# A recurrent layer and a cross attention in one kernel: key projection spread over six steps, both outer products on VectorE, and a reordered start of the attention

**Trace summary.** The page is one execution under the profiler, slowest core; times in us unless marked ns, Lnnn a source line. Parts: engine busy times, 40 slices in busy tenths (PEclk is TensorE's granted clock), DMA queues, the critical chain, the costliest instruction groups (busy, mean ns, idle before and its releaser), DMA issues.

```text
span 2843.4 us, 46126 instructions
## 1 busy us (share of the span) xinstructions
PE 2309.0 (81%) x15361; PEld 760.1 (27%) x15361; DVE 2123.1 (75%) x3450; ACT 1648.0 (58%) x3843; POOL 991.7 (35%) x940
## 2 busy tenths in 40 slices
PE   5677777755398888888888888888888888888887
PEld 2333334333122222222222222222222222222221
DVE  2888898884587777777777777777777777777760
ACT  3233323321037777677777767777777677777774
POOL 2522332320524333343443333434333343443301
PEclk8788888876579999999999999999999999999995
DMA  6355565443533333333333333333333333333200
GB/s 209 96 105 113 100 100 115 66 69 54 125 129 103 112 97 105 103 118 96 112 107 112 96 107 108 109 103 110 113 100 104 103 119 95 113 105 114 67 25 5
DMA packets 171285, 287.12 MB, mean 101 GB/s; under 512 B 83477, under 2 KB 110087, under 8 KB 168871
## 3 DMA queue, kind: packets, MB, share of 16 engines
q1 hardware_dynamic: 152224, 195.57, 28.3%
q0 software_dynamic: 12800, 65.81, 7.1%
q10 hardware_dynamic: 6022, 22.78, 2.5%
HBM read 200.03 MB, written 84.07 MB: 100 GB/s over the span
## 4 chain that ended last, share of the span: by engine, by line
PE 53%; ACT 13%; issue 4%; DVE 3%; DMA 0%; ACTq 0%; SPq 0%; POOL 0%; POOLq 0%; DVEq 0%
PE ps_o L1303 21%; PE ps_b L1289 15%; ACT probs L1484 13%; PE ps_m L1206 6%; PE ps_a L1241 4%; DVE mx L1521 2%; PE ps_a L1234 2%; PE ps_m L1261 1%; PE ps_m L1273 1%; PE ps_m L1217 1%; PE ps_m L1268 1%; PE ps_m L1253 0%; DVE kst L1505 0%; DMA k_blocks<-kp 0%; DVE kp L978 0%
## 5 line engine op out<-in xcount | busy, mean ns | idle before, releaser
L1521 DVE TENSOR_REDUCE mx<-ps_a 128x1 f32<-128x482 f32 (+1 forms) x2496 | 1511.8, 652 | 452.0 <-PE ps_a L1241 443.2
L1484 ACT ACTIVATE probs<-ps_b 128x400 f32<-128x400 f32 (+1 forms) x3072 | 1305.4, 510 | 302.4 <-PE ps_b L1289 299.5
L1289 PE MATMUL ps_b<-qst,kst 51*128 51x400 bf16 x3072 | 783.4, 339 | 231.3 <-ACT probs L1484 212.1
L1241 PE MATMUL ps_a<-kst,qst 48*128 48x482 bf16 (+1 forms) x2304 | 718.9, 377 | 20.7 <-DMA kst<-k_blocks 13.6
L1303 PE MATMUL ps_o<-probs,v 128*9 128x400 f32 x6144 | 669.7, 509 | 0.0
L1289 PEld LDWEIGHTS ps_b<-qst,kst 51*128 51x128 bf16 x3072 | 219.1, 94 | 883.8 <-ACT probs L1484 779.9
L1241 PEld LDWEIGHTS ps_a<-kst,qst 48*128 48x128 bf16 x2304 | 177.5, 94 | 213.1 <-DVE mx L1521 162.6
L301 POOL TENSOR_TENSOR x<-x,xn 128x400 f32<-128x400 f32 x80 | 94.3, 1206 | 293.0 <-DVE x L711 293.0
L1206 PE MATMUL ps_m<-ctx_t,wkv 128*128 128x482 f32 x360 | 194.1, 621 | 0.0
L978 POOL CAST max<-rowmax 128x13 bf16<-128x13 f32 x64 | 12.7, 198 | 511.1 <-DVE rowmax L1528 511.1
L1428 ACT ACTIVATE kvt<-ps_m,bkv 128x482 f32<-128x482 f32 (+1 forms) x90 | 59.6, 662 | 216.6 <-PE ps_m L1206 216.6
(11 more groups left out here) (166 smaller groups left out, 2317.2 us busy)
## 6 DMA issues: line engine op xcount, KB each, us to landing
ctx_t<-in_ctx_t POOLq DMA_DIRECT2D x32, 1444.0 KB, 8.0
k_blocks<-kp SPq DMA_DIRECT2D x192, 180.5 KB
kst<-k_blocks SPq DMA_DIRECT2D x128, 270.8 KB
mask<-mp_dram SPq DMA_DIRECT2D x96, 287.7 KB
mp_dram<-mp SPq DMA_DIRECT2D x32, 846.1 KB
vb<-v_dram SPq DMA_DIRECT2D x128, 200.0 KB, 4.5
ctx_t<-in_mask ACTq DMA_DIRECT2D x25, 722.0 KB, 6.1
mask<-in_mask POOLq DMA_DIRECT2D x32, 564.1 KB, 4.9
```

What stands on the lines that cost most here:

```text
L1241: mm = nc.tensor.matmul(dst, qst[i][rows, u % 2, t * P:(t + 1) * P], kst[i][rows, u % 2, s0:s0 + n], start=True, stop=not masked, skip_gro ...
L1289: mm = nc.tensor.matmul(dst[:, 0:QC], kst[i][side, u % 2, keys], qst[i][side, u % 2, :], start=True, stop=not masked, skip_group_check=True)
L1484: nc.scalar.activation(probs[s % 2][0:rows, u, :], ps_b[0:rows, (HK * s + k) % RING, 0:QC], ACT.Exp)\
L1521: nc.vector.tensor_reduce(mx[j][:, tile, chunk:chunk + 1], ps_a[:, step % RING, 0:n], AX, ALU.max)\
```

**Timings so far.**

| what | value |
| --- | --- |
| time, median of three runs | 2835.65 us |
| the profiled execution: time, span | 2845.25 us, 2843.4 us |
| recurrent layer, about | 0 to 700 us |
| first exponential of the attention | 816.69 us |
| TensorE, VectorE, ScalarE, GpSimd busy in 1900 to 2400 us | 440.88, 387.71, 356.78, 195.24 us of 500 |
| VectorE busy in 300 to 400 us and 400 to 500 us | 88.52, 88.52 us of 100 |
| TensorE granted clock in 850 to 2700 us | 1.00 of full speed |
| outer product, median: VectorE, GpSimd | 3.486, 8.582 us |
| one exponential of 128x400, mean; one row maximum | 0.512, 0.652 us |
| first half of one sequence (1505.61 to 1540.99 us) | 35.38 us |

**Computes.**

```python
# layer 0, for each time step; a is the outer product of k and v
a = k_t[:, :, :, None] * v_t[:, :, None, :]
out = einsum('bhk,bhkd->bhd', r_t, u * a + s)
s = a + w_t[:, :, :, None] * s
...
# layer 1
k = encoder_hidden_state @ Wk + bk
v = encoder_hidden_state @ Wv + bv
scores = einsum('bkgld,bksd->bkgls', q, k) * scale + mask
attn = softmax(scores, axis=-1)
out = einsum('bkgls,bksd->bkgld', attn, v) @ Wo + bo
x = layernorm(out + hidden_state) * gamma + beta
```

**Modification.** Four things are changed. In the recurrent layer the second of two outer products moves from GpSimd to VectorE, one pipeline turn later. In the attention's step `weigh` and the small work go from behind the fourth score unit to behind the third, and the key projection, two matmuls in each of steps 1 to 3, becomes one matmul in each of steps 6 to 11; the `scores_a` tiles that stood alone behind those matmuls go beside score units. The other small work gets other steps. The key parts of a later sequence are made and stored later in the sequence, by GpSimd, with each part stored as it is made. At the attention's beginning VectorE makes the first key parts ahead of its fills, GpSimd fills the first two key stacks, and queries are loaded ahead of keys.

```diff
                 if f is not None:
...
-                    if s is not None:
-                        pool.wait_ge(S["xh2_ready"], s * 4 + 4)
-                    outer(pool, nc.gpsimd, f, 1)
...
                 if s is not None:
                     outer(dve, nc.vector, s, 0)
+                    outer(dve, nc.vector, s, 1)
...
-        KV_STEPS, V_STEPS = (1, 2, 3), (9, 10)
-        MAX_STEP, ROWS_STEP, CHANNELS_STEP, PROJECT_STEP = 4, 5, 7, 8
+        KV_STEPS, V_STEPS = (6, 7, 8, 9, 10, 11), (9, 10)
+        MAX_STEP, ROWS_STEP, CHANNELS_STEP, PROJECT_STEP = (5, 4), 1, 3, 4
...
-            if j == 0 and s in KV_STEPS:
-                return (0, 1, 3)
-            if j == 0 and s % 4:
-                return (0, 3)
+            if j == 0:
+                return (0, 1, 2, 3) if s in KV_STEPS else (0, 1)
             return (0, 1, 3) if s % 2 else (0, 1, 2)
...
+        WEIGH_BEHIND = 2
...
                 for s in range(NS):
                     for k in range(HK):
                         scores_b(i, par, n, s, k, masked)
                         if k in maxima_behind(j, s):
                             step_a()
-                        if s == 0 and k == 1 and not (j == 0 and is_at(b, 0)):
-                            weigh(n - 1, par if j else 1 - par, 1 - j, NS - 1)
...
-                    if s >= 1:
-                        if s == 1:
-                            wait(pe, S["o_act"], n)
-                        weigh(n, par, j, s - 1)
-                    if j == 0 and s in KV_STEPS:
-                        chunk = s - KV_STEPS[0]
-                        for c in range(CH):
-                            if more2:
-                                keys_values(b + 2, chunk, c, ps_m, (kv_act, 3 * b + 6 + chunk) if chunk
...
-                            step_a()
...
+                        if k == WEIGH_BEHIND:
+                            if s in TAIL_STEPS[j]:
+                                step_a()
+                            if s >= 1:
+                                if s == 1:
+                                    wait(pe, S["o_act"], n)
+                                weigh(n, par, j, s - 1)
+                            elif not first:
+                                weigh(n - 1, par if j else 1 - par, 1 - j, NS - 1)
+                            beside_weighing(b, par, j, s, n, more, more2, first)
...
+                if j == 0 and s in KV_STEPS and more2:
+                    chunk, c = divmod(s - KV_STEPS[0], CH)
+                    keys_values(b + 2, chunk, c, ps_m, (kv_act, 3 * b + 6 + chunk) if chunk
...
+            def store_keys(b, *which):
+
+                for blk, part in enumerate(K_PART):
+                    if part in which:
+                        pool.dma_start(k_blocks[b, :, blk], kp[:, part, :]).then_inc(S["k_out"], 16)
...
             def k_parts(b, par):
+                src, rest = kvt[par][0:KV * HEAD, :], kr[:, :]
                 pool.wait_ge(S["kv_act"], 3 * b + 3)
-                parts(pool, nc.gpsimd, kp, kvt[par][0:KV * HEAD, :], kr[:, :], "kparts", b + 1)
+                nc.gpsimd.tensor_copy(kp[:, 0, :], src).then_inc(S["kparts_high"], 1)
+                pool.wait_ge(S["kparts_high"], b + 1)
+                nc.gpsimd.tensor_tensor(rest, src, kp[:, 0, :], ALU.subtract).then_inc(S["kparts_rest"], 1)
+                store_keys(b, 0)
...
+                if not is_at(b, B - 1, B - 2):
+                    keys_stored(b + 1)
+                    k_parts(b + 2, par)
...
                 if not is_at(b, B - 1):
                     load_negmax(2 * b + 2, 1 - par, 0)
+                if not is_at(b, B - 1, B - 2):
+                    load_keys(b + 2, par, 0)
...
-            for i in range(2):
-                for p in range(2):
-                    nc.vector.memset(kst[i][p * HALF_P + 32:(p + 1) * HALF_P, :, 0:S2], 1.0).then_inc(S["dve_set"], 1)
-                nc.vector.memset(kst[i][:, :, S2:NS * P], 0.0).then_inc(S["dve_set"], 1)
...
-            mask_flag()
             dve.wait_ge(S["kv_act"], 3)
             parts(dve, nc.vector, kp, kvt[0][0:KV * HEAD, :], kr[:, :], "kparts", 1)
+            mask_flag()
+            for i in (2, 3):
+                for p in range(2):
+                    nc.vector.memset(kst[i][p * HALF_P + 32:(p + 1) * HALF_P, :, 0:S2], 1.0).then_inc(S["dve_set"], 1)
+                nc.vector.memset(kst[i][:, :, S2:NS * P], 0.0).then_inc(S["dve_set"], 1)
```

More of the change, by code:

```diff
@@ L906, in build_attention @@
         K_OUT = 16 * len(K_PART)
-        ONES_SET, KST_SET, MASK_SET, PICK_SET = 3, 9, 15, 8
-        KST01_SET, V1_SET = 6, 10
+        QTAIL_SET, ONES_SET, KST01_SET, MASK_SET, PICK_SET = 4, 7, 13, 15, 8
+        V1_SET, KST23_SET = 4, 10
         V_TILES = [list(range(8)), list(range(8, NS))]
-        KV_STEPS, V_STEPS = (1, 2, 3), (9, 10)
-        MAX_STEP, ROWS_STEP, CHANNELS_STEP, PROJECT_STEP = 4, 5, 7, 8
+        KV_STEPS, V_STEPS = (6, 7, 8, 9, 10, 11), (9, 10)
+        MAX_STEP, ROWS_STEP, CHANNELS_STEP, PROJECT_STEP = (5, 4), 1, 3, 4
         UNIT_HEADS = (0, 2, 1, 3)
-        TAIL_STEPS = (5, 8, 11)
+        TAIL_STEPS = ((0, 2, 5), (5, 8, 11))
         def maxima_behind(j, s):
-            if j == 0 and s in KV_STEPS:
-                return (0, 1, 3)
-            if j == 0 and s % 4:
-                return (0, 3)
+            if j == 0:
+                return (0, 1, 2, 3) if s in KV_STEPS else (0, 1)
             return (0, 1, 3) if s % 2 else (0, 1, 2)
@@ L930, in plan_of_maxima @@
             todo = [[(2 * p + a, t, chunk) for a in range(2) for t in range(TILES) for chunk in range(3)] for p in range(2)]
-            sides = [1 - UNIT_HEADS[k] // 2 for s in range(NS) for k in maxima_behind(j, s)]
-            kv_sides = [1] * (len(todo[1]) - sides.count(1)) + [0] * (len(todo[0]) - sides.count(0))
-            assert len(sides) + len(kv_sides) == STEPA - 3 and len(kv_sides) == (CH * len(KV_STEPS) if j == 0 else 0)
             plan, until = [], []
             for s in range(NS):
-                plan += [todo[1 - UNIT_HEADS[k] // 2].pop(0) for k in maxima_behind(j, s)]
-                if s in TAIL_STEPS:
-                    plan.append((None, TILES, TAIL_STEPS.index(s)))
-                if j == 0 and s in KV_STEPS:
-                    plan += [todo[kv_sides.pop(0)].pop(0) for _ in range(CH)]
+                for k in range(HK):
+                    if k in maxima_behind(j, s):
+                        plan.append(todo[1 - UNIT_HEADS[k] // 2].pop(0))
+                    if k == WEIGH_BEHIND and s in TAIL_STEPS[j]:
+                        plan.append((None, TILES, TAIL_STEPS[j].index(s)))
                 until.append(len(plan))
             return plan, until
+        WEIGH_BEHIND = 2
         PLAN_A, UNTIL_A = zip(*[plan_of_maxima(j) for j in range(2)])
@@ L947, in step_after @@
         def step_after(j, s):
-            return UNTIL_A[j][s] + 1
+            return UNTIL_A[j][s]
         block = ctx.enter_context(nc.Block())
@@ L998, in need, with load_queries @@
                 sp.sem_inc(S["turn"], 1)
[L1000 to L1005, removed]
+            def load_queries(b, par, j):
                 i = slot(par, j, 0)
@@ L1017, in load_stack, with load_keys @@
                           .then_inc(S[f"kst_in{i}"], 16)
+            def load_keys(b, par, j):
+                i = slot(par, j, 0)
                 need(S["k_out"], K_OUT * (b + 1))
@@ L1022, in load_stack @@
                     sp.dma_start(kst[i][to, :, 0:S2], src).then_inc(S[f"kst_in{i}"], 16)
+            def load_stack(b, par, j):
+                load_queries(b, par, j)
+                load_keys(b, par, j)
             def load_negmax(m, par, j):
@@ L1047, in load_mask3 @@
                     sp.dma_start(mask3[i][:, n, :], mp_dram[b, :, n * SUB:(n + 1) * SUB, :]).then_inc(S["mask3_in"], 16)
-            sp.wait_ge(S["dve_set"], KST01_SET)
-            sp.wait_ge(S["kparts_ready"], 1)
+            sp.wait_ge(S["pool_set"], QTAIL_SET)
+            load_queries(0, 0, 0)
+            load_queries(0, 0, 1)
+            sp.wait_ge(S["pool_set"], KST01_SET)
+            load_keys(0, 0, 0)
+            load_keys(0, 0, 1)
+            load_queries(1, 1, 0)
+            sp.wait_ge(S["dve_set"], KST23_SET)
+            load_keys(1, 1, 0)
             sp.wait_ge(S["pool_set"], MASK_SET)
-            store_keys(0)
-            load_stack(0, 0, 0)
-            load_stack(0, 0, 1)
             sp.dma_start(mp_dram[:, :, L:3 * SUB, :].rearrange("b k l s -> (b k) (l s)"),
@@ L1059, in _ @@
             load_mask3(0, 0)
-            sp.wait_ge(S["kparts_ready"], 2)
-            store_keys(1)
-            load_stack(1, 1, 0)
+            load_negmax(0, 0, 0)
             sp.wait_ge(S["mparts_ready"], 2)
             store_mask(1)
-            load_negmax(0, 0, 0)
             def body(b, par):
@@ L1074, in body @@
                 sp.dma_start(x2b[:, :], x2_dram[b]).then_inc(S["x2_in"], 16)
[L1075 to L1079, removed]
                 if not is_at(b, 0):
```

(93 more changed lines are left out.)

**Effect.** Faster: a run takes 2.5% less time than it did.

The changed kernel takes 2767.63 us (median of four runs, 2764.93 to 2771.36) against 2841.2 us before (four runs, 2827.94 to 2846.97): a ratio of 0.9748 with a 95% interval of 0.9708 to 0.9789, 73.6 us less.

A forecast was written before the change was run, and what follows sets the result against it. The prediction took VectorE to bound the recurrent layer and TensorE's order of work to pace the attention. Savings of 30, 66 and 12 us summed to 108 us, about 2728 us; it predicted 2730 us, range 2670 to 2800.

The forecast's parts named there:

- The outer product: Recurrent layer: moving GpSimd's second outer product to VectorE saves 5 us in each of six or seven turns, 30 us.
- The projection: Attention's first half: six steps of 3.1 us, 18.6 us, replace 20.0 us; with smaller items 2.2 us a sequence, 66 us.
- single maxima tiles elsewhere: Attention, outside the projection steps: maxima tiles no longer standing alone add to the 2.2 us a sequence, without own size.
- The start of a half: Attention's steps 0 and 1: a short wait for the output copy, taken off the gain without a size of its own.
- The beginning: Attention's beginning, where TensorE waits 13.63 us for keys: overlapped stores and fills behind the parts save about 12 us.
- late keys: Attention: keys made after step 11 come 6 us too late in 30 sequences, about 2905 us; slower by over 1%: 0.06.

**Why the time came out inside the range, by another sum.**

The forecast was 2730 us, in a range of 2670 to 2800; 2767.63 us were measured.

**The main cause.** Two small parts of the change account for the measured 73.6 us. With the second outer product alone moved to VectorE, the kernel before got 37.6 us faster (2843.94 to 2806.36 us). With the weighing alone put once into every step, instead of early in step 0 of each half, it got 37.9 us faster (2845.01 to 2807.15 us). Together that is 75.5 us; that the two add up is inferred, as no run had both and nothing else. By this sum the rest of the change, the spread projection, the new plan of maxima, the later keys and the new beginning, comes to nothing in total. It holds losses, among them 14.4 us for the spread projection and 11.4 us for late mask fills, and, by difference, gains of about that size.

**The outer product: right, and some us too small.** The prediction read two `xi` operations of 7.73 us as VectorE held up by GpSimd's outer product, and counted 5 us in each of six or seven turns, 30 us. In the profiles the layer got 36.3 us shorter, and with this part alone the kernel got 37.6 us faster, though VectorE has 8 x 3.49 us more to do. (The layer ends at 705.5 and 707.5 us in the two profiles with GpSimd's product and at 669.2 to 673.9 us in the six without.) All `xi` operations now take 0.63 us. GpSimd's product of 8.58 us began at 366.32 us and ended near 374.9; the `xi` pair ran from 368.14 to 375.87. It is not always `xi` that is held: in five turns the first `xi` takes 7.18 to 7.19 us, in one turn a `sx` 7.13 us instead of 0.57, in one a `xr` 5.71 us instead of 0.56. The Trainium skill, page "SBUF — State Buffer", section "Who interferes with whom", says that a VectorE instruction with two SBUF inputs contends with a GpSimd instruction that reads SBUF, that the port pair which both use is an exclusive lock, and that issue order decides who blocks; the trace agrees. Where GpSimd's product began ahead of `sx` (136.34 and 136.58 us) it took 6.94 us, and that `sx` ended 0.43 us behind it. Where VectorE's `qp` began first (366.15 us), VectorE's operations up to 368.11 us took their usual time, GpSimd's product 8.58 us, and the `xi` that started 0.04 us later was held. In all, VectorE is busy for 519.3 us of the layer instead of 540.4, the new products included. It also waits less: ahead of the mixing 37.5 us for TensorE before and 16.7 after, since the new product stands there.

**The projection: the mechanism failed.** The prediction took 2.2 us a sequence, mostly by turning three steps of 4.64 us and three of 2.03 us into six of 3.1; 0.8 us of it, for single maxima tiles elsewhere, had no sum behind it. A step with one projection matmul takes 3.23 us, so the block saves 0.6 us instead of 1.4. Moreover the spreading is no gain: with both matmuls back in one step the changed kernel got 14.4 us faster (2753.26 us). What helps is that no maxima tile stands alone: putting two of them alone behind the matmuls of that kernel cost 76.5 us. Beside a score unit a tile starts at the same time as it (1547.40 and 1547.41 us). This fits the Trainium skill, page "TensorEngine Tiling (Array Packing)", section "Key Properties", by which different tiles of the array work in parallel.

**The start of a half: what it missed.** The prediction counted steps 0 and 1 of a half as a small loss. There lay the attention's gain: 0.30 us at each start, 0.62 of the 0.77 us by which a sequence got shorter. Before, the weighing of the last half stood behind the second score unit of step 0, 1.26 us after the one ahead of it and 3.22 us before the next. ScalarE then had two exponentials to take and ran dry a second time: it was busy for 3.54 us of these 4.48, and with one weighing in every step for 3.55 of 4.18. Whether the weighing stands behind the third or the fourth unit of a step, on the other hand, hardly matters: behind the fourth, the changed kernel took 2763.66 us, 4.0 less. Of the remaining plan the first half gains about 1.0 us (34.97 with the old plan and one weighing in every step, 33.93 changed) and the second loses 0.9 (27.20 to 28.08), where a maxima tile now stands between the third unit and the weighing.

**The beginning: a new wait.** The forecast 12 us did not come; the stretch to the first maxima went from 47.84 to 48.50 us. Keys were indeed loaded sooner, but GpSimd's mask fills of 7.4 us had moved behind the second sequence's key parts, and the maxima wait for them. With the fills in GpSimd's idle time ahead of these parts the kernel took 2756.25 us, 11.4 less.

**The end: not foreseen.** Before, the clock falls to 1.2 GHz at the start of the last sequence in most executions, and in the profile that sequence takes 20 us longer. The prediction did not look there. With one weighing in every step the clock stayed at 2.4 GHz there in all six profiles that have this order; it makes about 19 of the 37.9 us that this order alone gave, and the times of that kernel lie within 5.5 us. Why the order keeps the clock up stays open.

**The other side: late keys.** The prediction's main risk was that keys, made and stored later, would come too late. They did not: in the changed kernel their load is issued at 1513.59 us, lands 3.1 to 7.1 us after its issue, and is needed near 1523; of the 21.6 us that TensorE waits ahead of its maxima tiles 21.1 are the mask fills.

**The sum.** Forecast and profile: 30 and 36.3 us for the recurrent layer, 66 and 23.0 for the sequences, 12 and 1.1 for the beginning, none and 19.8 for the last sequence; 108 and 80.3 in all, 73.6 by the medians. The time lay in the range by luck: a gain that was not foreseen made up for part of two that did not come.

**What to carry to other kernels.**

Before you move work away from a busy VectorE, look in the timeline for instructions of VectorE that last several times their usual time while GpSimd works on SBUF: here giving VectorE 28 us more to do made the kernel 38 us faster. Which one is held can differ from turn to turn: here it was `xi` in five, `sx` in one and `xr` in one. In a loop that is paced by a short ring between engines, look at the irregular places, where two blocks of the same kind come close and then none, ahead of the regular steps: see whether the engine behind the ring runs dry there. Keep small tiles beside work that they can share the array with. When set-up work is reordered, list who waits for each piece: the piece that is now last is the new wait.

**What the runs showed of the hardware.**

In the kernel before, TensorE's granted clock fell from 1.00 to 0.50 of full speed at the start of a stretch without maxima tiles, after TensorE had been busy for 2.06 of 3 us. It was low for all of the last sequence but the stretch from 2785 to 2795 us, with steps of 3.0 instead of 2.0 us. With one weighing in each step it stayed at 1.00 although TensorE was busy for 1.99 of 3 us there. With the old order, and only the outer product moved, it stayed at 1.00 in the profiled execution, too, with 2.07 of 3 us busy at the same place. What the clock reacts to stays open; a busy share alone does not tell it.
